# Unscaled gate and up weights with the scales applied out of PSUM, and scaled down weights in three products

### Which function is being tuned?

```python
g = sigmoid(einsum('btd,ed->bte', u, gate_w) + gate_b)
u_g = u * g
...
y = c * s + d_eff * u_g                 # s: the recurrence over u_g
...
s_full = jnp.repeat(s, 128, axis=1)     # scales by group of 128 inputs
return vals * s_full                    # vals: the 16 values of a nibble
...
gate_up = einsum('bsh,oh->bso', x, w_gu)        # 512 -> 2 x 1408
h = silu(gate) * up
y = einsum('bsi,hi->bsh', h, w_down)            # 1408 -> 512
return y / sqrt(mean(y * y, axis=-1) + EPS)
```

### What does the change do?

Gate and up hold the unscaled values in one part W, and take two products (W X1, W X2) for each of the four groups of 128 inputs; each group of a chunk has a PSUM bank of its own, three banks in turn. ScalarE takes the first group out with its scale, VectorE the other three, each added to a sum in SBUF (Tg, Tu). GpSimd then multiplies silu(gate) and up and makes H2. Down holds scaled weights in two parts (V1, V2), takes three products per block, has the tokens in the rows, and sums a tile's 11 chunks in PSUM; the scaling passes and the transposes of the output are gone. The layernorm's row normalisations go from VectorE to ScalarE, the gate's sigmoid is formed by tanh, the sum h_hi + h_lo on GpSimd is gone, SBUF is laid out anew, and the orders of all engines are rebuilt: down runs two chunks behind, and one block of it follows each group. The transposes and the gate product now share one bank instead of two.

```diff
-            def project(dst, col, n, first, done):
-                for k in range(DC):
-                    if first:
-                        pe.wait_ge(S_["x1_ok"], 4 * n + k + 1)
-                    for w in (W1, W2):
-                        nc.tensor.matmul(dst[:, :], w[:, k, col:col + P], X1[:, k, :],
-                                         start=(k == 0 and w is W1), stop=False)
-                for k in range(DC):
...
-                    ins = nc.tensor.matmul(dst[:, :], W1[:, k, col:col + P], X2[:, k, :],
-                                           start=False, stop=(k == DC - 1))
-                ins.then_inc(S_[done], 1)
+            def project(n, i, k):
...
+                for kind in (0, 1):
+                    g = group(q, kind, k)
+                    if g >= 3:
+                        q_, k_, kind_ = (g - 3) // (2 * DC), (g - 3) % (2 * DC) // 2, (g - 3) % 2
+                        if k_ == 0:
+                            pe.wait_ge(S_["ev_a"], by_act(q_, kind_))
+                        else:
+                            pe.wait_ge(S_["ev_v"], by_dve(q_, kind_, k_))
...
+                    dst, col = turn[g % 3], HID * kind + P * i
+                    nc.tensor.matmul(dst[:, :], W[:, k, col:col + P], X1[:, k, :], start=True, stop=False)
+                    nc.tensor.matmul(dst[:, :], W[:, k, col:col + P], X2[:, k, :], start=False, stop=True
+                                     ).then_inc(S_["grp_mm"], 1)
-            def down(n, i):
...
-                    nc.tensor.matmul(yps[c_][:, :], V[:, i, P * c_:P * (c_ + 1)], H1[:, q % 2, :],
-                                     start=True, stop=False)
-                pe.wait_ge(S_["h2_ok"], START + q + 1)
-                for c_ in range(DC):
-                    nc.tensor.matmul(yps[c_][:, :], V[:, i, P * c_:P * (c_ + 1)], H2[:, q % 2, :],
-                                     start=False, stop=True).then_inc(S_["d_mm"], 1)
+            def down(q, s):
...
+                rows_ = slice(P * s, P * (s + 1))
+                nc.tensor.matmul(yps[s][:, :], H1[:, q % 2, rows_], V1[:, i, :], start=(i == 0), stop=False)
+                nc.tensor.matmul(yps[s][:, :], H1[:, q % 2, rows_], V2[:, i, :], start=False, stop=False)
+                nc.tensor.matmul(yps[s][:, :], H2[:, q % 2, rows_], V1[:, i, :], start=False, stop=(i == NCH - 1)
+                                 ).then_inc(S_["d_mm"], 1)
...
+            def step(n, j, bt):
...
+                    project(n, i, 0)
+                    if q >= 2:
+                        down(q - 2, 0)
+                    if with_a and i in (0, 1):
+                        gate(bk, m, 2 * i)
...
+                    project(n, i, 1)
+                    if q >= 2:
+                        down(q - 2, 1)
+                    project(n, i, 2)
...
+            def first_part(q, kind):
+                t = (Tg, Tu)[kind]
+                act.wait_ge(S_["grp_mm"], group(q, kind, 0) + 1)
...
+                nc.scalar.activation(t[:, q % 2, :], turn[group(q, kind, 0) % 3][:, :], ACT.Copy,
+                                     scale=gsc[:, NCH * kind + q % NCH, 0:1]).then_inc(S_["ev_a"], 1)
...
-            def chunk_gs(n, i):
...
-            def chunk_h(n, i):
...
-            def evict(n, i):
...
+            def add_parts(q, k):
+                for kind in (0, 1):
+                    t = (Tg, Tu)[kind][:, q % 2, :]
+                    dve.wait_ge(S_["grp_mm"], group(q, kind, k) + 1)
...
+                    nc.vector.scalar_tensor_tensor(out=t, in0=turn[group(q, kind, k) % 3][:, :],
+                                                   scalar=gsc[:, blk, k:k + 1], in1=t, op0=ALU.mult, op1=ALU.add
+                                                   ).then_inc(S_["ev_v"], 1)
...
+                    add_parts(q, 1)
+                    if with_p and i in (4, 5):
+                        stats_p(r, 2 * i - 8)
...
+                    add_parts(q, 2)
+                    if n and i == 1:
+                        final(n - 1, 0)
+                        final(n - 1, 1)
...
+                    if with_p and i == 0:
+                        scan(r, 0)
+                        scan(r, 1)
...
+                    if with_p and i in (4, 5):
+                        add_x(r, 2 * i - 7, apb)
...
+                    add_parts(q, 3)
```

More of the change, by code:

```diff
@@ L185, in hT_of, with group, by_act, by_dve @@
         def hT_of(m):
[L186 to L196, removed]
+            return chan_a if m % 2 or not early_tile(m) else chan_p
+        def group(q, kind, k):
+            return 2 * DC * q + 2 * k + kind
+        def by_act(q, kind):
+            return 2 * q + kind + 1
+        def by_dve(q, kind, k):
+            return 6 * q + 2 * (k - 1) + kind + 1
+        def downs(q, s):
+            return NSUB * q + s + 1
         GROUPS = [("gu", g, 1) for g in range(DC)] + [("dn", c_, min(4, NCH - c_)) for c_ in range(0, NCH, 4)]
@@ L294, in adaln_block_kernel, with __init__, bank_of @@
         class Banks:
-            def __init__(self, banks=bank):
+            def __init__(self, banks):
                 self.hist, self.banks = [], banks
             def take(self, eng, piece, m=None, r=None, bt=None):
[L300 to L304, removed]
+                k = len(self.banks)
+                if len(self.hist) >= k:
+                    freed(eng, *self.hist[-k])
                 self.hist.append((piece, m, r, bt))
[L306 to L311, removed]
+                return self.banks[(len(self.hist) - 1) % k]
+        TURNS = [x for x in PROLOGUE if x[0] in ("gate", "deff", "yT", "hT2", "xA")]
+        def bank_of(item):
+            return bank[TURNS.index(item) % 2]
         block = ctx.enter_context(nc.Block())
@@ new lines, in step @@
+                if n:
+                    store_out(n - 1, 2)
+                    store_out(n - 1, 3)
+                if m + 1 < NT:
+                    for s in range(NSUB):
+                        load_x_attn(m + 1, s)
+                if r < NT:
+                    for s in range(NSUB):
+                        store_x_new(r, s)
+            for n in range(NT):
+                step(n)
+            for s in range(NSUB):
+                load_x_final(NT - 1, s)
+            for s in range(NSUB):
+                store_out(NT - 1, s)
@@ new lines, in add_out, with dq_low @@
+            def add_out(n, s):
+                pool.wait_ge(fin_in[s], 16 * n + 16)
+                pool.wait_ge(S_["y_used"], 4 * n + s + 1)
+                nc.gpsimd.tensor_tensor(fin[s], rows[:, s, :], fin[s], ALU.add).then_inc(S_["out_ok"], 1)
+            def dq_low(c_):
+                pool.wait_ge(S_["dq_w1"], c_ + 1)
+                nc.gpsimd.tensor_tensor(V2[:, c_, :], raw[:, c_ % 2, :], V1[:, c_, :].bitcast(F32),
+                                        ALU.subtract).then_inc(S_["dq_w2"], 1)
@@ L610, in _ @@
-            last = NB * TPB - 1
-            for n in range(NB * TPB):
-                step(n, n + TPB <= last, n + 1 <= last, n + TPB + 1 <= last)
-            add_part(last, NCH - 1)
+                    rstd_a(q, 2 * item[2], 2 * item[2] + 2)
+                if kind == "dq" and q >= NGU:
+                    dq_low(q - NGU)
+                if kind == "normp":
+                    rstd_p(0, 2 * q, 2 * q + 2)
+                if kind == "split_wg":
+                    for k in range(DC):
+                        pool.wait_ge(S_["g_hi"], k + 1)
+                        nc.gpsimd.tensor_tensor(WG2[:, k, :], WG[:, k, :], WG1[:, k, :].bitcast(F32),
+                                                ALU.subtract).then_inc(S_["g_lo"], 1)
@@ new lines, in step @@
+            def step(n):
+                for i in range(NCH):
+                    q = NCH * n + i
+                    if n and i == 2:
+                        row_scale(n - 1, 2, 3)
+                    if q:
+                        chunk_h(q - 1)
+                    if n and i == 2:
+                        row_scale(n - 1, 3, 4)
+                        add_out(n - 1, 0)
+                    if q:
+                        chunk_h2(q - 1)
+                    if n:
+                        if i == 1:
+                            row_scale(n - 1, 0, 2)
+                        if i == 2:
+                            add_out(n - 1, 1)
+                        if i == 3:
+                            add_out(n - 1, 2)
+                            add_out(n - 1, 3)
+                    if n + 1 < NT:
+                        if i == 4:
+                            rstd_p(n + 1, 0, 2)
+                        if i == 5:
+                            rstd_p(n + 1, 2, 4)
+                    if n + TPB + 1 < NT:
+                        if i == 6:
+                            rstd_a(n + TPB + 1, 0, 2)
+                        if i == 7:
+                            rstd_a(n + TPB + 1, 2, 4)
@@ L614, in _ @@
+            for n in range(NT):
+                step(n)
+            chunk_h(NQ - 1)
+            chunk_h2(NQ - 1)
```

(172 more changed lines are left out.)

1088 lines of the change are left out of this document (451 added, 637 removed).

### What does the profiler show before the change?

The page is one execution under the profiler, slowest core; times in us unless marked ns, Lnnn a source line. Parts: engine busy times, 40 slices in busy tenths (PEclk is TensorE's granted clock), DMA queues, the critical chain, the costliest instruction groups (busy, mean ns, idle before and its releaser), DMA issues. The chain is left out here.

```text
span 1795.4 us, 22679 instructions
## 1 busy us (share of the span) xinstructions
PE 1667.7 (93%) x7616; PEld 1317.5 (73%) x7616; DVE 1213.1 (68%) x1948; ACT 650.7 (36%) x1163; POOL 766.3 (43%) x870
## 2 busy tenths in 40 slices
PE   6874899999999999999999999999999999999997
PEld 2332677778787777878777787877778787888885
DVE  3665576775867677586767768686776767676754
ACT  3442434334342423434242333424333333333332
POOL 1330435345453444535353454535344343434344
PEclk8987899999999999999999999999999999999999
DMA  7413021212203121210212131031212121111110
GB/s 200 149 69 112 24 90 63 83 59 93 72 36 101 59 83 60 101 64 36 100 53 82 60 111 59 36 100 54 88 54 83 59 65 59 59 60 59 60 48 24
DMA packets 78266, 131.33 MB, mean 73 GB/s; under 512 B 15667, under 2 KB 16190, under 8 KB 78150
## 3 DMA queue, kind: packets, MB, share of 16 engines
q1 hardware_dynamic: 78150, 129.88, 22.3%
HBM read 79.51 MB, written 50.34 MB: 72 GB/s over the span
## 5 line engine op out<-in xcount | busy, mean ns | idle before, releaser
L543 POOL TENSOR_TENSOR h<-silu_up,h 128x512 fp32r<-128x512 f32 x176 | 233.6, 1327 | 429.8 <-ACT h L707 429.8
L1331 PE MATMUL gate_ps<-ffn_x,gu_w 128*128 128x512 f32 x1408 | 358.7, 397 | 16.3 <-DVE silu_up L1014 14.6
L1331 PE MATMUL up_ps<-ffn_x,gu_w 128*128 128x512 f32 x1408 | 349.8, 390 | 0.0
L1042 DVE SCALAR_TENSOR_TENSOR y_acc<-y_ps,dn_scale,y_acc 128x512 f32<-128x512 f32 x480 | 329.7, 743 | 7.7 <-PE y_ps L1355 7.7
L528 POOL TENSOR_TENSOR y_acc<-y_part,y_acc 128x512 f32<-128x512 f32 x160 | 211.5, 1322 | 288.2 <-ACT y_part L723 288.2
L1331 PEld LDWEIGHTS gate_ps<-ffn_x,gu_w 128*128 128x128 f32 x1408 | 258.9, 189 | 70.9 <-DVE silu_up L1014 17.6
L1331 PEld LDWEIGHTS up_ps<-ffn_x,gu_w 128*128 128x128 f32 x1408 | 263.2, 188 | 54.7
L707 ACT ACTIVATE h<-silu_up 128x512 fp32r<-128x512 f32 x176 | 111.0, 631 | 490.7 <-DVE silu_up L1023 489.3
L1014 DVE SCALAR_TENSOR_TENSOR silu_up<-gate_ps,silu_up 128x512 f32<-128x512 f32 x176 | 120.6, 685 | 146.8 <-ACT silu_up L700 146.7
L1351 PE MATMUL y_ps<-h,dn_w 128*128 128x512 f32 x704 | 199.9, 401 | 19.8 <-ACT h L707 17.0
L1023 DVE SCALAR_TENSOR_TENSOR silu_up<-up_ps,silu_up 128x512 f32<-128x512 f32 x176 | 121.1, 688 | 113.1 <-PE up_ps L1336 111.4
(11 more groups left out here) (124 smaller groups left out, 2010.2 us busy)
## 6 DMA issues: line engine op xcount, KB each, us to landing
rows<-in_L_attn_u_dram SPq DMA_DIRECT2D x64, 256.0 KB, 5.9
ug_scratch<-ugo SPq DMA_DIRECT2D x64, 256.0 KB, 2.8
chan<-ug_scratch SPq DMA_DIRECT2D x64, 256.0 KB, 4.3
xb<-in_L_attn_u_dram SPq DMA_DIRECT2D x64, 256.0 KB, 4.2
xnew_scratch<-xb SPq DMA_DIRECT2D x64, 256.0 KB, 2.9
xb<-xnew_scratch SPq DMA_DIRECT2D x32, 256.0 KB, 2.7
two<-xnew_scratch SPq DMA_DIRECT2D x32, 256.0 KB, 3.2
out_dram<-xb SPq DMA_DIRECT2D x32, 256.0 KB, 2.0
```

What stands on the lines that cost most here:

```text
L543: nc.gpsimd.tensor_tensor(H2[:, q % 2, :], S[:, q % 2, :], H1[:, q % 2, :].bitcast(F32), ALU.subtract).then_inc(S_["h2_ok"], 1)
L1042: nc.vector.scalar_tensor_tensor(out=acc[:, c_, :], in0=yps[c_][:, :], scalar=dscale[:, c_, i:i + 1], in1=acc[:, c_, :], op0=ALU.mult, op1 ...
L1331: nc.tensor.matmul(dst[:, :], w[:, k, col:col + P], X1[:, k, :], start=(k == 0 and w is W1), stop=False)
```

### How fast was the old version?

| | before |
|---|---|
| time, median of 3 runs (lowest to highest) | 1795.88 us (1795.35 to 1796.42) |
| the profiled execution: its time, its span | 1797.23 us, 1795.4 us |
| TensorE busy (PE) | 1667.7 us, 93% |
| VectorE busy (DVE) | 1213.1 us, 68% |
| ScalarE busy (ACT) | 650.7 us, 36% |
| GpSimd busy (POOL) | 766.3 us, 43% |
| VectorE, first chunk of the down product out of PSUM (L1033) x32 | 22.6 us |
| VectorE, row normalisation of the gated part (L890) x64 | 46.2 us |
| TensorE waiting in all for ScalarE's H1 (L1351), for VectorE's gate (L1331) | 17.0 us, 14.6 us |

### Did it help?

The edit saved 9.6% of the run time.

| | before | after |
|---|---|---|
| time, median | 1795.62 us (1794.01 to 1796.42, 4 runs) | 1622.88 us (1619.29 to 1624.38, 4 runs) |
| the profiled execution: its time, its span | 1797.23 us, 1795.4 us | 1619.29 us, 1616.4 us |
| VectorE busy | 1213.1 us | 1266.7 us |
| first gate product of the steps starts at | 188.7 us | 194.0 us |

The ratio of after to before is 0.9036, 95% interval 0.902 to 0.9052: faster by 172.7 us. The forecast was 1650 us, between 1580 and 1740.

A forecast was written before the change was run, and what follows sets the result against it. The prediction took TensorE to bound the steps: 1796 us less 187 us (160 us of products, 27 us of transposes) gave 1609 us, and some 40 us of new stops led to a forecast of 1650 us, between 1580 and 1740.

The forecast's parts named there:

- TensorE bounds the steps: In the sixteen steps after the preparation, TensorE is busy 96.66 us of a 100 us window, VectorE 70.35 us.
- 704 fewer products are worth 160 us: On TensorE in the steps: 28 products per chunk instead of 32 over 176 chunks, each about 0.23 us, 160 us less.
- the transposes 27 us: On TensorE: the 256 transposes of the output go, worth 30.6 us at most, say 27 us.
- VectorE's work rises to about 1260 us, some 85% of a step: On VectorE: about 695 us of passes go, 1056 PSUM evictions of 725 to 785 us come; work about 1260 us.
- what VectorE does between two evictions stops TensorE for some 40 us in all: With three banks in turn, each scan, final scaling or residual add between evictions stops TensorE, some 40 us in all.
- 2 to 4 us for every step: In each step, 2 to 4 us more stops of TensorE from VectorE's operations between evictions, some 40 us in all.
- The preparation should stay about as long: Before the sixteen steps: the preparation was to take about as long as before.
- 1609 us, if the waits stay as they are: Whole kernel: 1796 us less 187 us of TensorE's work, all on the path, with waits unchanged; the forecast expected them to change.
- a whole chunk of other products hid such operations: In the old order's steps: a chunk of other TensorE products hid VectorE's scans (1.71 us each), final scalings and residual adds.
- 1796 - 187: Whole kernel: time before less the products' 160 us and the transposes' 27 us, giving 1609 us.
- The counter-case: In the steps: nearly all VectorE's other operations, about 34 us a step, add to TensorE's time: 1817 us; slower, chance 0.10.

### Why was the prediction right, and where its sum was off?

The main cause: TensorE bounds the kernel, and the change takes 704 products of 0.227 us off its path. With those 704 products put back into the kernel after, and nothing else, the time was 1746.0 us against 1622.9: 123 us of the 172.7 are theirs. By count they are 160 us (704 x 0.227); the other 37 us went, as an estimate, into stops that the new order has anyway: 1746.0 - 160 = 1586 us is what it would take without these, and two other runs end there, 1584.6 us with VectorE's evictions cut to 64 columns and 1586.4 us with its scans, splits and output scalings cut to 64 columns. The other 49 us are what the new order gives with the number of products unchanged (1795.2 to 1746.0). The 256 output transposes that it drops, estimated at 27 us from the 30.6 us of their row, and the stops at the scans of the old order (with these scans cut to 64 columns the kernel before took 27.6 us less) are together of about that size; the transposes were not measured alone.

The count alone is not enough. With the products per chunk cut from 32 to 28 in the old order, the time was 1755.3 us, 40 us less instead of 160. TensorE's waits there for ScalarE's H1 rose from 17.0 to 44.2 us, for VectorE's gate from 14.6 to 26.6 us, and for the split input from none to 25.9 us, and its granted clock fell to 0.50 after some of these waits, for 118.7 us of the steps in all. As an estimate, 63 us more of idle time and 58 us of full speed lost to the clock make up what is missing of the 160 us. So the smaller count alone gave 40 us and the new order alone 49 us; both together gave 172.7 us, and the 84 us left over came only with both. In the kernel after, the waits for ScalarE's H1 are gone. That it is the two chunks by which down runs behind, with a block of it after each group, that lets the gain of the products arrive is the likeliest reading; no part of the new order was tested alone.

Point by point:

- That TensorE bounds the steps, that 704 fewer products are worth 160 us and the transposes 27 us: right for the bound and the products. The transposes were not measured alone; in the trace of before one starts 0.109 us behind another, so that 256 make 28 us. A chunk without other work on TensorE went from 7.25 to 6.43 us, close to 28/32.
- That VectorE's work rises to about 1260 us, some 85% of a step: right, 1266.7 us, and 88% in a window of 100 us.
- That what VectorE does between two evictions stops TensorE for some 40 us in all: right. With VectorE's evictions cut to 64 columns the kernel after took 38.3 us less, and with its scans, splits and output scalings cut instead 36.4 us less. (The forecast named scans, output scalings and residual adds; the splits it did not name, and the residual adds were not cut.) The waits listed for evictions come to 14.7 us; with the short evictions TensorE's idle time in the steps fell by 19.4 us and its busy time, for the same products, by 20.0 us. The forecast of 2 to 4 us for every step was right only on average: about 1.5 us in the twelve steps with the gated part, 4 to 5 us in the others. And it is not each operation for its length: one eviction of each chunk done twice, a further 0.74 us on VectorE and 131 us in all, cost 60.2 us.
- "The preparation should stay about as long": the first gate product of the steps came 5.3 us later, at 194.0 us instead of 188.7, and at 198.2 to 199.7 us in the traces of the four other kernels with the new order. Why was not looked into.
- The step that failed is what followed "1609 us, if the waits stay as they are": I added the new stops to all of the old ones, and held that in the old order a whole chunk of other products hid such operations. It did not: with only its scans cut short the kernel before took 1767.6 us, 27.6 us less, and these stops went with the old order. As far as the traces show idle time, the waits in total did stay about as they were: TensorE is idle in the steps for 47.5 us before and 52.5 us after. 1796 - 187 - 28 + 38 = 1619 us, where 1623 were measured and 1650 forecast. That this closes so well is in part luck. The two prices are from different kernels, and the sum leaves out what about cancels: in the old order waits for VectorE's gate (14.6 us) and for its row normalisation (7.0 us), which are gone too, and in the new one 19.6 us for the tail of the recurrence, which the forecast did not see and neither set of short operations took away, and the longer preparation.
- The counter-case, that nearly all of VectorE's other work would add to TensorE's time (1817 us), did not come: the stops are 2.4 us a step, against the 34 us of such work.

### What carries over to other kernels?

When an order of work is rebuilt, price the stops of the old order too: those that hang on its chain go with it, and adding new stops to a time that still holds the old ones counts both. Fewer products on the bounding engine shorten a kernel only if the chain between two of its products is covered by other work; try the smaller count in the old order before crediting the count alone. With three PSUM banks in turn it was here not the evictions that stopped TensorE but the other operations put between them; about half of these stops hid in its busy time, and only cutting operations to a few columns priced them whole.

### What did the runs show of the hardware?

TensorE's granted clock fell after stops, and the work behind them paid. With 28 products a chunk in the old order the engine stood for 2.15 us until 680.06 us; from 681.45 to 688.28 us the granted clock was 0.50, though the engine was busy for 6.22 of these 6.83 us, and eight products took 3.78 us instead of 1.98. That is a stretch at 1.2 GHz, where the rest ran at 2.4. Over the steps of that run the clock was 0.96. In the steps of before and after it was 1.00, but for one short stretch near their start: after a wait of 1.8 us before, and in a wait of 6.2 us after. Other waits of up to 1.8 us did not move it. The Trainium skill, TensorE: Matmul & The Clock Gate, section "What's actually happening", says that the gate has these two states and follows how busy the engine has been; the rows agree as to the two levels.

VectorE's split of the layer's input, the same 128x512 subtraction of two SBUF tiles, took 683 to 693 ns in all 64 cases of before and 675 to 1783 ns, median 1374, in after. The 25 of after with no large operation of GpSimd beside them took 675 to 693 ns; the 39 that started while one ran took 929 to 1783 ns, and each ended 546 to 553 ns after it. In before the subtraction started first in all 15 cases with an overlap, and kept its time. One of the 39:

```profile
653.05 2.21 POOL L540 TENSOR_TENSOR up_sum<-up_sum,gate_sum 128x512 f32<-128x512 f32 x1 [3.93 <-ACT gate_sum L712]
...
654.03 1.78 DVE L981 TENSOR_TENSOR ffn_x<-chan_p,ffn_x 128x512 fp32r<-128x512 f32 x1
```

GpSimd's multiplication ends at 655.26 us and VectorE's subtraction 0.55 us later. The Trainium skill, SBUF — State Buffer, section "SBUF: two separate sides", says that a VectorE operation with two SBUF inputs and a GpSimd operation that reads SBUF block each other on a shared pair of ports, the one that starts first holding it; the rows agree with it. So the new order also puts these operations, which stand between evictions, beside GpSimd's. What that costs of the 38 us was not measured.
